# A convolution and mixture-of-experts block: another interleaving of the convolution's steps, z and the slots taken elsewhere

## The chip, the cores and the metric

The kernel runs on one core of a Trainium2 chip. Its time is the device time of one execution in microseconds. The core has five engines with queues of their own: PE (TensorE, matrix products), DVE (VectorE), ACT (ScalarE), POOL (GpSimd) and SP (which here issues DMAs). Each engine takes its instructions strictly in the order in which they are written, and waits at a semaphore until another engine or a DMA has raised it.

## The reference

Eight images of 64 channels and 16x16 pixels go through four stages, in fp32:

```python
x = x + conv0(ln_channels(x))     # deformable 3x3 convolution, silu behind it
t = t + ffn0(ln(t))               # t: the 2048 tokens; 8 experts, 2 per token, width 682
x = x + attention1(ln_channels(x))  # linear attention, 8 heads of 32
t = t + ffn1(ln(t))               # 16 experts, 2 per token, width 128
```

The convolution stage, which the change is about, computes per image

```python
y   = cv1 @ ln(x) + b
v   = y @ vp.T + vp_b
dw  = depthwise3x3(y) + dw_b
off, mask = split(dw @ om.T + om_b)        # per pixel, group (8) and tap (9)
d   = sum over taps k of mask_k * bilinear(v, pixel + tap_k + off_k)
z   = silu(batchnorm(cv2 @ (op @ d)))
x   = x + z
```

## The kernel before

The image is the unit of work of the convolution stage, n = 0 to 7. The bilinear sampling is done without a gather: weights along the columns (hats of |distance|, tile sb_hats, spread by DMA to sb_hx) enter a product on PE, and weights along the rows (sb_hy) are multiplied in afterwards on DVE.

**Preparing an image** (stream "a" in the code). PE transposes the image to tokens (x_tokens), DVE takes mean and variance and normalises (stats and norm with j = 0; POOL computes the reciprocal root of the variance, lines 1388 and 1390), PE transposes back (xn_channels) and multiplies by cv1 (line 463). ACT writes the result twice (ypad, line 780, and yrep, line 781). PE then does 12 matrix products of the depthwise convolution (line 479, three steps depthwise_row), the offsets (line 486), 32 value products (line 472, four steps value_rows, "value rows" below) and nine column products (line 499, in three groups). DVE forms sb_vbd (step values, line 1046), the low part of each group of columns (line 1071), two row distances (line 1055) and two row weights (line 1063).

**The taps** (stream "t"). An image has 9 taps times 2 halves of the pixels, 18 units. For each, PE does four products into one of two PSUM pairs ps_t (line 514), and DVE multiplies them by row weights into one of three buffers sb_prod (line 1085). For tap 0 it writes sb_acc directly. For the other 16 units POOL adds sb_prod to sb_acc (line 1351, 128x1024). sb_prod being threefold, DVE can be three products ahead of POOL, and PE two units ahead of DVE.

**After the last addition** (stream "p"). DVE reduces sb_acc to sb_dsum (sampled, line 1093), PE transposes it, ACT copies it to sb_dT, PE multiplies (z, line 528), ACT applies silu with the batch norm (line 826, in place in the PSUM bank pb), DVE adds the image (x1, line 1100), PE transposes to tokens and ACT copies them to sb_x1t (line 830). Then follow stats and norm with j = 1, both reading the bank pb, and the router: logits, top (maxima, indices and the one-hot of line 1116), hits (POOL), rank (PE and DVE), picks (POOL, line 1404), slots (a reduction on DVE at line 1133, then a copy to integers on ACT at line 847), and the scatter, four indirect DMAs issued by POOL (line 1363). The bank pb is shared by all these.

While the taps of one image run, the next image is prepared and the last one is finished. What comes when is written out by hand: streams() lists the steps of ten streams, and for each engine WEAVE is a string whose letters say from which stream the engine takes its next step. The function walk goes along the string and skips steps that the engine has no part in.

After the stage the router's tables are made (route), then expert tiles run (lines 568 to 608), then attention with the second router (gather of rows with line 1382, scatter with line 1363, per image), and the second expert stage with the final combination.

## Time and profile before

| what | us |
|---|---|
| median of three executions | 921.21 |
| lowest and highest | 918.25, 922.21 |
| the profiled execution | 918.25 |
| its span, first to last instruction | 916.4 |
| convolution stage, to the last addition on POOL | 419.5 |
| first expert stage, to the first gather | 622.6 |
| attention and second router, to the last scatter | about 773 |

The profile is of one execution. Its span is a little shorter than that execution's time, the rest lies around it. PE's work has two kinds: products (PE) and the loading of weights (PEld), which overlaps them. A line such as `L1351 POOL ...` is line 1351 of the kernel before; out<-in names the tiles that it writes and reads.

### The profile page before, as it was taken

To read this page: it belongs to the slowest core of one execution; us is meant where nothing else is said; L and a number is where in the kernel's file an instruction comes from. 1 tells how busy PE (TensorE), PEld (TensorE's weight loads), DVE (VectorE), ACT (ScalarE), POOL (GpSimd) and SP (SyncE) were. 2 spreads that over 40 slices of the span, in tenths; PEclk is the share of its full clock that TensorE was granted. 3 is DMA by queue.
4 is the path that set the end of the run, shared out by engine and by line. 5 is a ranking of instruction groups with operands and counts; after the bars stand their busy time and mean duration, and the time that the engine had idled before them with its cause. 6 is when DMAs were issued, how large, how long until landed. Compare 5 with 4: busy or idle time off the path is not lost.

```text
span 916.4 us, 10354 instructions
## 1 busy us (share of the span) xinstructions
PE 599.2 (65%) x3032; PEld 446.3 (49%) x3032; DVE 538.9 (59%) x1018; ACT 322.0 (35%) x536; POOL 465.7 (51%) x364
## 2 busy tenths in 40 slices
...
GB/s 359 145 151 80 144 58 150 167 146 171 142 163 151 168 145 68 151 0 23 153 129 160 151 159 171 147 45 15 12 30 23 30 15 33 128 129 138 100 33 37
DMA packets 67013, 101.22 MB, mean 110 GB/s; under 512 B 25742, under 2 KB 45198, under 8 KB 66958
## 3 DMA queue, kind: packets, MB, share of 16 engines
...
q8 instruction: 25, 0.41, 0.2%
...
## 4 chain that ended last, share of the span: by engine, by line
PE 32%; DVE 19%; issue 18%; POOL 13%; ACT 9%; SPq 5%; DMA 4%; POOLq 0%; DVEq 0%; ACTq 0%
DVE sb_prod L1085 6%; POOL sb_yg L1382 5%; POOL xs L1363 5%; PE ps_pa L479 4%; PE ps_t L514 4%; PE ps_c L472 3%; PE ps_t L581 2%; PE ps_pb L599 2%; DVE sb_hats L1160 2%; DVE sb_hats L1071 2%; ACT sb_hats L859 2%; PE ps_t L582 1%; PE ps_t L590 1%; PE ps_t L589 1%; PE ps_c L499 1%
## 5 line engine op out<-in xcount | busy, mean ns | idle before, releaser
L1351 POOL TENSOR_TENSOR sb_acc<-sb_acc,sb_prod 128x1024 f32<-128x1024 f32 x128 | 300.2, 2376 | 12.0 <-DVE sb_prod L1085 11.7
L1382 POOL DMA_INDIRECT sb_yg<-ys,sb_jdx x64 | 61.4, 959 | 295.3 <-DMA ys<-sb_yt 277.3
L514 PE MATMUL ps_t<-sb_vbd,sb_hx 128*128 128x256 f32 x576 | 139.9, 391 | 69.9 <-DVE sb_prod L1085 57.8
L1085 DVE TENSOR_TENSOR sb_prod<-ps_t,sb_hy 128x1024 f32<-128x1024 f32 x128 | 153.6, 1216 | 41.7 <-PE ps_t L514 31.9
L514 PEld LDWEIGHTS ps_t<-sb_vbd,sb_hx 128*128 128x128 f32 x576 | 110.1, 267 | 100.2 <-DVE sb_prod L1085 70.1
L1363 POOL DMA_INDIRECT xs<-sb_xr,sb_idx x64 | 64.4, 1007 | 25.4 <-issue 15.8
L1213 DVE TENSOR_TENSOR sb_hid<-ps_t,sb_hid 114x512 f32<-114x512 f32 x69 | 46.4, 686 | 46.3 <-ACT sb_hid L880 41.0
L499 PE MATMUL ps_c<-sb_dwT,sb_omx 128*128 128x256 f32 x144 | 53.5, 527 | 14.8 <-DVE sb_hats L1071 10.2
L880 ACT ACTIVATE sb_hid<-ps_t 114x512 f32<-114x512 f32 x69 | 41.2, 599 | 48.0 <-PE ps_t L582 47.9
L499 PEld LDWEIGHTS ps_c<-sb_dwT,sb_omx 128*128 128x128 f32 x144 | 34.9, 259 | 23.3 <-issue 17.4
L479 PE MATMUL ps_pa<-sb_ypad,sb_diag 128*64 128x256 f32 x96 | 40.8, 599 | 8.2 <-ACT sb_yrep L781 8.2
L581 PE MATMUL ps_t<-sb_hx,sb_hats 128*114 128x256 f32 x138 | 42.6, 330 | 0.0
L1388 POOL TENSOR_TENSOR sb_rs<-sb_mv,sb_epst 128x2 f32<-128x2 f32 x32 | 6.3, 197 | 67.7 <-DVE sb_mv L1018 67.5
L582 PE MATMUL ps_t<-sb_hx,sb_hats 128*114 128x256 f32 x138 | 36.6, 286 | 0.0
L589 PE MATMUL ps_t<-sb_hx,sb_hats 128*114 128x256 f32 x138 | 36.3, 284 | 0.0
L590 PE MATMUL ps_t<-sb_hx,sb_hats 128*114 128x256 f32 x138 | 36.1, 283 | 0.0
L702 PE MATMUL ps_c<-sb_wide,sb_nt 128*128 128x128 f32 x64 | 14.0, 358 | 32.2 <-DMA sb_nt<-xs 29.0
L581 PEld LDWEIGHTS ps_t<-sb_hx,sb_hats 128*114 128x114 f32 x138 | 25.0, 181 | 18.1 <-issue 13.8
...
L810 ACT ACTIVATE ps_c<-ps_c 128x768 f32<-128x768 f32 x24 | 19.1, 794 | 39.3 <-PE ps_c L499 39.3
L568 PE MATMUL ps_c<-sb_wide,sb_xt 128*128 128x128 f32 x46 | 10.0, 300 | 34.8 <-DVE sb_hx L1206 23.3
L479 PEld LDWEIGHTS ps_pa<-sb_ypad,sb_diag 128*64 128x64 f32 x96 | 19.2, 216 | 25.5 <-issue 14.7
...
## 6 DMA issues: line engine op xcount, KB each, us to landing
...
```

What stands on the lines that cost most here:

```text
L479: last = mm(pa[0:C, 0:PIX], diag[:, 2 * i + a, :], ypad[:, i:i + H, 2 * a:2 * a + W], start=(i == 0 and a == 0), stop=(i == 2 and a == 1))
L499: last = mm(cb[:, i * PIX:(i + 1) * PIX], omx[:, k * P:(k + 1) * P], dwT[n % 2][:, :], start=True, stop=True)
L514: last = mm(tb[u % 2][:, j * 256:(j + 1) * 256], hx[q % 3][:, j, o:o + P], vbd[n % 2][:, j * 256:(j + 1) * 256], start=True, stop=True)
L581: mm(d, w13[b][:, o:o + CH0], xh[b][:, :], start=True, stop=False)
L582: last = mm(d, w13[b][:, o:o + CH0], xl[b][:, :], start=False, stop=True)
L589: mm(d, w13[b][:, o:o + CH0], xh[b][:, :], start=True, stop=False)
L590: last = mm(d, w13[b][:, o:o + CH0], xl[b][:, :], start=False, stop=True)
L1085: v.tensor_tensor(o.rearrange("p (g c q) -> p g c q", g=G, q=H), tb[u % 2][:, :].rearrange("p (g c q) -> p g c q", g=G, q=H), w, ALU.mult) ...
L1213: v.tensor_tensor(h, h3[q % 2][0:CH0, :], h, ALU.mult).then_inc(s_dve_hid, 1)
L1351: g.tensor_tensor(acc[n % 2][:, t, :], acc[n % 2][:, t, :], prod[a % 3][:, :], ALU.add).then_inc(s_pool_acc, 1)
L1363: g.indirect_dma_start(out=xs, out_offset=bass.IndirectOffsetOnAxis(ap=idx[m][:, TT * n + t, z:z + 1], axis=0), in_=xr[n % 4][:, t, :], in ...
L1382: g.indirect_dma_start(out=yg[b][:, t, z, :], out_offset=None, in_=ys[0:NJT[m] * TILE, :], in_offset=bass.IndirectOffsetOnAxis(ap=jdx[m][: ...
```

## The change

It has five parts.

1. WEAVE: the five strings are written anew. For the convolution stage the steps of the streams a, t and p stand in another order on PE, ACT, DVE and POOL, and one step of SP moves. In the attention stage the steps of images 2, 4 and 6 move a few places on PE, ACT and DVE. The strings of the expert stages are the same.
2. The nine steps column of an image on PE become three steps columns of three products each.
3. The silu of z goes to a new SBUF tile sb_zT and no longer back into the bank pb, and the addition of x1 reads it there.
4. stats and norm with j = 1 read sb_x1t, no longer the bank pb.
5. The copy of the slots to integers moves from ACT to DVE, behind the reduction; semaphore counts follow.

```diff
 WEAVE = {
     "pe": """
-        aaaaaaaaaa aaaaaaaaaa atttttatat taaataaaaa ttaaatttaa atttaaatta ttttpaptap tttaaataaa aattaaattp tpaaatttaa aatttpatta
+        aaaaaaaaaa aaaaattttt atattaaata aaaattattt atttaatttt ttaaptaaap aaaaapttat ttapttptaa ptttttaatt taaataaaaa ptaptttapt
...
     "pool": """
-        ttaatttttt tttttttttt attttttptt tttttttttt aptttptttt tpsttttttt pttattttpt ttttpstttt tttpttattt tptttttpst ttttttptta
+        ttaatttttt tttttttttt atttttttpt ttttpttapt ttttttttst tttptttptp ttattttttt ttstttpttt ptpttttatt ttttttstpt ttttptptat
...
-                 ("depthwise", n), ("offsets", n), *(("value_rows", n, i) for i in range(4)), ("values", n), *column_group(n, 0), ("row_distances", n, 0), ("row_distances", n, 1), ("row_weights", n, 0),
-                 ("row_weights", n, 1), *column_group(n, 1), *column_group(n, 2)]
+                 ("depthwise", n), ("offsets", n), *(("value_rows", n, i) for i in range(4)), ("values", n), ("columns", n, 0), ("row_distances", n, 0), ("row_distances", n, 1), ("row_weights", n, 0),
+                 ("row_weights", n, 1), ("columns", n, 1), ("columns", n, 2)]
...
+        zT = sb("zT", [C, PIX])
...
@@ PE
-            def column(n, k):
-                r, i = divmod(k, TRI)
+            def columns(n, r):
                 q = NTRI * n + r
-                if k == 0:
-                    pe.wait_ge(s_act_dw, n + 1)
+                pe.wait_ge(s_act_dw, n + 1)
+                if r == 0:
                     pe.wait_ge(s_act_c, n + 1)
-                elif i == 0:
+                else:
                     pe.wait_ge(s_act_hh, 3 * q)
                     pe.wait_ge(s_dve_hl, q)
-                last = mm(cb[:, i * PIX:(i + 1) * PIX], omx[:, k * P:(k + 1) * P], dwT[n % 2][:, :], start=True, stop=True)
-                if i == TRI - 1:
-                    last.then_inc(s_pe_col, 1)
+                for i in range(TRI):
+                    k = TRI * r + i
+                    last = mm(cb[:, i * PIX:(i + 1) * PIX], omx[:, k * P:(k + 1) * P], dwT[n % 2][:, :], start=True, stop=True)
+                last.then_inc(s_pe_col, 1)
@@ ACT
-                af(pb[0:C, 0:PIX], pb[0:C, 0:PIX], ACT.Silu, scale=bns[:, 2:3], bias=bns[:, 3:4]).then_inc(s_act_z, 1)
+                af(zT[:, :], pb[0:C, 0:PIX], ACT.Silu, scale=bns[:, 2:3], bias=bns[:, 3:4]).then_inc(s_act_z, 1)
...
-            def slots(n, m):
-                act.wait_ge(s_dve_rn[m], n + 1)
-                at = slice(TT * n, TT * n + TT)
-                af(idx[m][:, at, :], slot[m][:, at, :], ACT.Copy).then_inc(s_act_ix[m], 1)
@@ DVE
-                return (tokens(pb), x2t[n % 2], x3t[:, TT * n:TT * n + TT, :])[j - 1]
+                return (x1t[:, TT * n:TT * n + TT, :], x2t[n % 2], x3t[:, TT * n:TT * n + TT, :])[j - 1]
...
-                v.tensor_tensor(x1T[:, :], xT[n % 3][:, :], pb[0:C, 0:PIX], ALU.add).then_inc(s_dve_x1, 1)
+                v.tensor_tensor(x1T[:, :], xT[n % 3][:, :], zT[:, :], ALU.add).then_inc(s_dve_x1, 1)
...
                 v.tensor_reduce(slot[m][:, at, :], pick[m][:, :, :, :], AX, ALU.add).then_inc(s_dve_rn[m], 1)
+                dve.wait_ge(s_dve_rn[m], 2 * n + 1)
+                v.tensor_copy(idx[m][:, at, :], slot[m][:, at, :]).then_inc(s_dve_rn[m], 1)
@@ POOL
-                pool.wait_ge(s_act_ix[m], n + 1)
+                pool.wait_ge(s_dve_rn[m], 2 * n + 2)
```

The new lines lie lower in number (line 514 is 510 in the changed kernel, 1085 is 1076, 1351 is 1344).

The first place is PE's queue while the taps of image 1 run and image 2 is prepared. ps_t rows are taps, L479 the depthwise products, L486 the offsets, L472 the value rows, L443 the transposes of x1, L463 cv1. Before:

```order
L514 MATMUL ps_t1<-sb_vbd1,sb_hx0 128x256 x4
L463 MATMUL ps_pa<-sb_xnT,sb_flat 128x256
L443 MATMUL ps_pb<-sb_wide,sb_x1T 128x64 x2
L514 MATMUL ps_t0<-sb_vbd1,sb_hx1 128x256 x4
L514 MATMUL ps_t1<-sb_vbd1,sb_hx1 128x256 x4
L514 MATMUL ps_t0<-sb_vbd1,sb_hx1 128x256 x4
L479 MATMUL ps_pa<-sb_ypad,sb_diag 64x256 x6
L514 MATMUL ps_t1<-sb_vbd1,sb_hx1 128x256 x4
L486 MATMUL ps_pa<-sb_omym,sb_dwT0 128x144 x2
L472 MATMUL ps_c<-sb_vp,sb_yrep 128x64 x16
L514 MATMUL ps_t0<-sb_vbd1,sb_hx1 128x256 x4
L514 MATMUL ps_t1<-sb_vbd1,sb_hx1 128x256 x4
```

With the change, from cv1 on (L459 cv1, L444 the transposes of sb_dsum, L510 taps, L475 depthwise, L524 z, L482 offsets, L468 value rows, L439 transposes):

```order
L459 MATMUL ps_pa<-sb_xnT,sb_flat 128x256
L444 MATMUL ps_pb<-sb_wide,sb_dsum 64x128 x2
L510 MATMUL ps_t1<-sb_vbd1,sb_hx0 128x256 x4
L475 MATMUL ps_pa<-sb_ypad,sb_diag 64x256 x6
L524 MATMUL ps_pb<-sb_dT,sb_opcv 64x256
L482 MATMUL ps_pa<-sb_omym,sb_dwT0 128x144 x2
L468 MATMUL ps_c<-sb_vp,sb_yrep 128x64 x16
L439 MATMUL ps_pb<-sb_wide,sb_x1T 128x64 x2
L510 MATMUL ps_t0<-sb_vbd1,sb_hx1 128x256 x4
L510 MATMUL ps_t1<-sb_vbd1,sb_hx1 128x256 x4
L496 MATMUL ps_c<-sb_dwT0,sb_omx 128x256 x3
```

Three taps stood ahead of the depthwise products and one between them and the offsets; now one stands ahead, and none until the transposes of x1 are done, and z has moved behind the depthwise products.

The second place is DVE's queue while the taps of image 5 run and image 6 is prepared. sb_prod rows are products of taps, sb_vbd is values, sb_hats columns, sb_hy row distances (x2) and row weights, sb_x1T the addition of x1, sb_st1 and sb_mv1 the stats of image 4. Before:

```order
L1100 TENSOR_TENSOR sb_x1T<-sb_xT1,ps_pb 64x256
L1012 BN_STATS sb_st1<-ps_pb 128x6 x2
L1018 BN_AGGR sb_mv1<-sb_st1 128x2 x2
L1085 TENSOR_TENSOR sb_prod2<-ps_t0,sb_hy1 128x1024
L1036 TENSOR_SCALAR sb_xr0<-ps_pb,sb_mv1,sb_rs1 128x128 x2
L1046 SCALAR_TENSOR_TENSOR sb_vbd0<-sb_vh,sb_wide,sb_vm 128x1024
L1085 TENSOR_TENSOR sb_prod0<-ps_t1,sb_hy1 128x1024
L1085 TENSOR_TENSOR sb_prod1<-ps_t0,sb_hy1 128x1024
L1071 TENSOR_TENSOR sb_hats0<-ps_c,sb_hats0 128x768
L1055 TENSOR_TENSOR sb_hy0<-ps_pa,sb_wide 128x1152 x2
L1085 TENSOR_TENSOR sb_prod2<-ps_t1,sb_hy1 128x1024
L1063 TENSOR_TENSOR sb_hy0<-sb_hy0,ps_pa 128x1152
```

With the change:

```order
L1076 TENSOR_TENSOR sb_prod2<-ps_t1,sb_hy1 128x1024
L1037 SCALAR_TENSOR_TENSOR sb_vbd0<-sb_vh,sb_wide,sb_vm 128x1024
L1091 TENSOR_TENSOR sb_x1T<-sb_xT1,sb_zT 64x256
L1062 TENSOR_TENSOR sb_hats0<-ps_c,sb_hats0 128x768
L1046 TENSOR_TENSOR sb_hy0<-ps_pa,sb_wide 128x1152 x2
L1003 BN_STATS sb_st1<-sb_x1t 128x6 x2
L1009 BN_AGGR sb_mv1<-sb_st1 128x2 x2
L1076 TENSOR_TENSOR sb_prod0<-ps_t0,sb_hy1 128x1024
L1054 TENSOR_TENSOR sb_hy0<-sb_hy0,ps_pa 128x1152 x2
L1027 TENSOR_SCALAR sb_xr0<-sb_x1t,sb_mv1,sb_rs1 128x128 x2
L1076 TENSOR_TENSOR sb_prod1<-ps_t1,sb_hy1 128x1024
L1062 TENSOR_TENSOR sb_hats1<-ps_c,sb_hats1 128x768
```

Values and columns, the row distances and now also x1 and stats stand in one run of six rows ahead of a product, and both row weights with norm ahead of the next; before, x1 and stats stood ahead of one product, norm and values ahead of the next, columns and row distances ahead of the fourth, and a product stood between the row weights.

The third place is POOL's queue in the same image. sb_acc rows are additions, sb_rs the reciprocal root, DMA the scatter. Before:

```order
L1351 TENSOR_TENSOR sb_acc1<-sb_acc1,sb_prod0 128x1024
L1351 TENSOR_TENSOR sb_acc1<-sb_acc1,sb_prod1 128x1024
L1351 TENSOR_TENSOR sb_acc1<-sb_acc1,sb_prod2 128x1024
L1351 TENSOR_TENSOR sb_acc1<-sb_acc1,sb_prod0 128x1024
L1351 TENSOR_TENSOR sb_acc1<-sb_acc1,sb_prod1 128x1024
L1388 TENSOR_TENSOR sb_rs1<-sb_mv1,sb_epst 128x2
L1390 TENSOR_TENSOR sb_rs1<-sb_rs1,sb_mhalf 128x2
L1363 DMA xs<-sb_xr3,sb_idx0 32768x128 x4
L1351 TENSOR_TENSOR sb_acc1<-sb_acc1,sb_prod2 128x1024
```

With the change:

```order
L1344 TENSOR_TENSOR sb_acc1<-sb_acc1,sb_prod2 128x1024
L1344 TENSOR_TENSOR sb_acc1<-sb_acc1,sb_prod0 128x1024
L1344 TENSOR_TENSOR sb_acc1<-sb_acc1,sb_prod1 128x1024
L1356 DMA xs<-sb_xr3,sb_idx0 32768x128 x4
L1344 TENSOR_TENSOR sb_acc1<-sb_acc1,sb_prod2 128x1024
L1381 TENSOR_TENSOR sb_rs1<-sb_mv1,sb_epst 128x2
L1383 TENSOR_TENSOR sb_rs1<-sb_rs1,sb_mhalf 128x2
L1344 TENSOR_TENSOR sb_acc1<-sb_acc1,sb_prod0 128x1024
L1344 TENSOR_TENSOR sb_acc1<-sb_acc1,sb_prod1 128x1024
L1344 TENSOR_TENSOR sb_acc1<-sb_acc1,sb_prod2 128x1024
```

Six additions of the image stood ahead of the reciprocal root and the scatter (the last five are shown); now three stand ahead of the scatter, and the reciprocal root comes one addition later.

## Rows read from the trace of the kernel before

**Rows 1.** Part 1 of the page: busy us, share of the span, instructions, per engine.

```profile
PE 599.2 (65%) x3032; PEld 446.3 (49%) x3032; DVE 538.9 (59%) x1018; ACT 322.0 (35%) x536; POOL 465.7 (51%) x364
```

**Rows 2.** Busy us by stretch: PE, PEld, DVE, ACT, POOL; then clock, DMA share, GB/s.

```profile
100.20:145.40 45.20, 36.08 (x152) 26.61 (x152) 34.53 (x43) 20.53 (x27) 40.03 (x21) 0.66 0.42 102
...
288.60:334.10 45.50, 35.97 (x165) 27.15 (x165) 37.23 (x52) 19.46 (x27) 43.56 (x27) 0.73 0.58 159
```

**Rows 3.** Part 5 of the page: count, busy us and mean ns, idle time before.

```profile
L1351 POOL TENSOR_TENSOR sb_acc<-sb_acc,sb_prod 128x1024 f32<-128x1024 f32 x128 | 300.2, 2376 | 12.0 <-DVE sb_prod L1085 11.7
```

**Rows 4.** Waits from 57.9 to 419.6 us: total us, times, longest.

```profile
POOL sb_acc L1351 <- DVE sb_prod L1085: 11.7, 10, 2.7
POOL sb_rs L1388 <- DVE sb_mv L1018: 7.5, 7, 1.5
...
DVE sb_prod L1085 <- PE ps_t L514: 31.9, 21, 4.1
DVE sb_x1T L1100 <- ACT ps_pb L826: 22.8, 7, 4.8
```

**Rows 5.** Timeline of POOL, image 1: start, us, what, in brackets idle before.

```profile
124.28 8.01 POOL L1351 TENSOR_TENSOR sb_acc<-sb_acc,sb_prod 128x1024 f32<-128x1024 f32 x3 [1.50 <-DVE sb_prod L1085]
133.47 2.38 POOL L1351 TENSOR_TENSOR sb_acc<-sb_acc,sb_prod 128x1024 f32<-128x1024 f32 x1 [1.19 <-DVE sb_prod L1085]
```

**Rows 6.** Timeline of ACT and PE, image 1's taps, image 2's preparation.

```profile
108.55 0.96 ACT L780 ACTIVATE sb_ypad<-ps_pa,sb_flat 64x256 f32<-64x256 f32 x2 [1.22 <-PE ps_pa L463]
109.52 1.96 ACT L781 ACTIVATE sb_yrep<-ps_pa,sb_flat 64x2048 f32<-64x2048 f32 x1
...
111.19 1.23 PE L514 MATMUL ps_t<-sb_vbd,sb_hx 128*128 128x256 f32 x4 [0.46 <-DVE sb_prod L1085]
112.34 5.23 PE L479 MATMUL ps_pa<-sb_ypad,sb_diag 128*64 128x256 f32 x12
...
118.73 3.68 PE L472 MATMUL ps_c<-sb_vp,sb_yrep 128*128 128x64 f32 x32
122.22 1.19 PE L514 MATMUL ps_t<-sb_vbd,sb_hx 128*128 128x256 f32 x8
```

**Rows 7.** Timeline of DVE, images 1 and 5: the steps between the products.

```profile
101.55 2.33 DVE L1093 TENSOR_REDUCE sb_dsum<-sb_acc 128x64 f32<-128x1024 f32 x2
...
307.42 1.28 DVE L1046 SCALAR_TENSOR_TENSOR sb_vbd<-sb_vh,sb_wide,sb_vm 128x1024 fp32r<-128x1024 f32 x1
...
310.88 0.94 DVE L1071 TENSOR_TENSOR sb_hats<-ps_c,sb_hats 128x768 fp32r<-128x768 f32 x1
311.75 2.61 DVE L1055 TENSOR_TENSOR sb_hy<-ps_pa,sb_wide 128x1152 f32<-128x1152 f32 x2
...
315.59 1.35 DVE L1063 TENSOR_TENSOR sb_hy<-sb_hy,ps_pa 128x1152 f32<-128x1152 f32 x1
```

**Rows 8.** Timeline of PE and POOL, image 5.

```profile
299.68 0.64 PE L528 MATMUL ps_pb<-sb_dT,sb_opcv 64*64 64x256 f32 x2
300.31 0.76 PE L486 MATMUL ps_pa<-sb_omym,sb_dwT 128*128 128x144 f32 x4
...
303.24 0.20 POOL L1388 TENSOR_TENSOR sb_rs<-sb_mv,sb_epst 128x2 f32<-128x2 f32 x1 [0.54 <-DVE sb_mv L1018]
...
309.56 16.32 POOL L1351 TENSOR_TENSOR sb_acc<-sb_acc,sb_prod 128x1024 f32<-128x1024 f32 x7
```

**Rows 9.** Lines 1116 and 1100: ns shortest/median/longest; convolution, attention, convolution.

```profile
L1116 DVE TENSOR_TENSOR sb_oh<-sb_wide,sb_ix x7: 453/1730/1753, 142.1 to 395.6; 128x32 f32<-128x32 f32 x7
...
L1116 DVE TENSOR_TENSOR sb_oh<-sb_wide,sb_ix x8: 224/225/225, 656.3 to 763.9; 128x64 f32<-128x64 f32 x8
...
L1100 DVE TENSOR_TENSOR sb_x1T<-sb_xT,ps_pb x8: 411/413/414, 107.4 to 424.8; 64x256 f32<-64x256 f32 x8
```

**Rows 10.** Waits of POOL from 620 to 775 us, the attention stage.

```profile
POOL sb_pick L1404 <- DVE sb_rank L1125: 16.8, 8, 2.4
...
POOL xs L1363 <- ACT sb_idx L847: 8.7, 8, 1.9
```

More of the change, by code:

```diff
@@ new lines @@
+        patptpattt pttttattta tatttaaapa aaaaptattp ttatptpatt tptttttttt ptpttpttpp ttptttttpp ppppxxuudd uxuduuddxd dududduxud
+        udduxddudu dduxududdu xddududdux ududduxddu dudduxudud duxddududd uxududduxd dududduxud udduxddudu dduxududdu xddududdux
+        ududduxddu dudduxudud duxddududd uxududdudu duddduddhe eeeehoeeoe ooorroohro eeeererhoe reoeooorro ohroeeeere rhoereoeoo
+        orroohroee eererhoere oeooorroor orrrxxuxdu duddxdduxd xduuxdddud dxdxuxduud ddxduxdddx uuxddduddx dxuuddddhh hhhhhh
@@ L61 @@
-        ppttpptpat taaatatata ttptattttp ttppttptpt ptpttptptt tttphppppp pxxxuuxxuu xxduuuduxx uudxxuuudu xxuudxxuuu duxxuudxxu
+        aaaaaaaaat taatattttt tttataaata tatattttaa ttaptttpta pttaaaptat atapttaapt ttaptttttp ttataaapta atapttptta pttptptata
+        ttttptttap ttaaaptaap tatptttptp tttaattatp tttptaptta aaptatatap ttptaaptat ttttpttapa aaptaaptat ptttptpttt aattattttp
+        tttapttaaa ptaaptatpt ttaptptttt ttptttptpt ptpttptptt tttphppppp pxxxuuxxuu xxduuuduxx uudxxuuudu xxuudxxuuu duxxuudxxu
@@ L107, in streams @@
             "r": tails}
-def column_group(n, r):
-    return [("column", n, TRI * r + i) for i in range(TRI)] + [("columns", n, r)]
 def routing(n, m):
@@ L325, in build @@
             "s_dve_m", "s_pe_at", "s_dve_x3"))
-        s_dve_g, s_dve_rn, s_act_ix, s_dve_rt = two("s_dve_g"), two("s_dve_rn"), two("s_act_ix"), two("s_dve_rt")
+        s_dve_g, s_dve_rn, s_dve_rt = two("s_dve_g"), two("s_dve_rn"), two("s_dve_rt")
         s_gz = two("s_gz")
@@ L749, in _ @@
             steps = {"x_tokens": x_tokens, "xn_channels": xn_channels, "cv1": cv1_product, "value_rows": value_rows, "depthwise_row": depthwise_row,
-                     "offsets": offsets, "column": column, "tap": tap, "sampled": sampled, "z": z_product, "x1": x1, "xf": xf_channels,
+                     "offsets": offsets, "columns": columns, "tap": tap, "sampled": sampled, "z": z_product, "x1": x1, "xf": xf_channels,
                      "logits": logits, "rank": rank_products, "mx": mx_channels, "up": up, "down": down, "mout": mout,
```

29 lines of the change are left out of this document (11 added, 18 removed).

## The prediction

> **What bounds the kernel now.** I read the busy shares first [rows 1]: no engine is full over the whole span, so the stages have to be read apart. Up to 419.5 us runs the convolution stage, which the change reorders. In the table by stretch, one image takes 45.5 us from 288.6 on, with POOL busy 43.6 and DVE 37.2 of them [rows 2]. A "sample" is below an image's 18 taps; tap 1,3,0 is image 1, tap 3, half 0. POOL's work is 128 additions of 2.38 us [rows 3], 2.33 back to back (seven in 16.32), and four scatters per image, 5.2 us together: from 303.24 to 309.56 lie a pair for the rsqrt, 1.1, and the scatters [rows 8]. Its idle time from the first addition to 419.6 us is 11.7 us for products and 7.5 for the mean and variance (sb_mv): 19.2 us in all [rows 4]. That is the whole prize here. DVE is no spare engine: it waits 31.9 us for PE's taps and 22.8 for the z chain (ACT, line 826) [rows 4]. So three engines are nearly level, and the order decides how often POOL runs dry. Between DVE and POOL lie three products (7.0 us of POOL's work), between PE and DVE two PSUM pairs: a stretch of PE without taps is hidden only if these are full when it begins.
>
> **The fill, sample 1.** Up to tap 1,1,0 the orders agree, but for the transposes of image 2's input, about 0.5 us of PE, now ahead of tap 0,8,1. Before, PE did taps 1,3,0 to 1,4,0, the depthwise products (5.23 us), one tap, the offsets (0.76 [rows 8]), the value rows (3.68), then two taps [rows 6]. POOL still stood 1.50 us at 122.8 and 1.19 at 132.3 [rows 5]. Now tap 1,2,1 is the last before the depthwise products, and z, offsets, value rows and x1 follow without a tap. I work it out:
> - sb_dsum ends at 104.9 (two reductions, 2.33 us [rows 7]), tap 1,1,1's product at 106.0; POOL adds it to 108.5, and 1,2,0 and 1,2,1 to 113.0.
> - ACT's yrep (1.96 us, behind ypad's 1.0) is ready at 108.0, 3 us behind cv1. PE's block is depthwise, z (0.64 [rows 8]), offsets, value rows and two small transposes: 108.0 + 5.2 + 0.6 + 0.7 + 3.7 + 0.3 = 118.5. Tap 1,3,0 takes 0.6 to 1.2 [rows 6], its product 1.2: 120.9. POOL stands 8.0 us.
> - Then DVE has values (1.3), columns (0.9), both row distances (2.6), norm and row weights (1.35 each) among its products of 1.2 [rows 7], with nothing stored: three short stops at 1,4,1, 1,6,0 and 1,7,0, 1.4 + 1.2 + 0.3 = 2.9 us. With the 4.0 us of stops before 101 us, which stay, and 2.6 at the first two products of sample 1, POOL's idle time to its last addition of sample 1 is 17.5 us, against 9.0 before. **+8.5.**
>
> **Samples 2 to 6.** T is the end of the last addition of the sample before. In sample 5 PE begins the depthwise products at T - 0.9 and ends the value rows at T + 8.3; tap 5,2,1 is multiplied at T + 10.6. Before its product of 5,3,0 DVE must now do values, x1, columns, both row distances and stats: 1.3 + 0.4 + 0.9 + 2.6 + 0.6, with a wait for ACT's columns to T + 13.7. So stats ends at T + 17.7 and 5,3,0 at T + 18.8. POOL has finished three additions (7.0), the scatter (5.2) and 5,2,1 by T + 14.5: it waits 3.2 us for stats. Both row weights stand before 5,3,1, which comes at T + 23.7 where it is due at 21.2: 2.5 more. With 0.3 at the router's one-hot that is 6.0 us, against 0.54 before the rsqrt of the same image in the old order [rows 8]. The old order had six additions, then the scatter, and afterwards seven additions in one piece of 16.3 us [rows 8], since DVE was nearly three products ahead when the row distances came.
>
> The same walk gives, new against old: sample 2 4.1 to 5.1, sample 3 2.0 to 0.4, sample 4 3.1 to 1.5, sample 6 2.0 to 1.5, sample 7 1.0 to 1.1. Each new one is for taps at PE's faster rate behind the block (about 0.6 us); at 1.2 us a tap, as ahead of the block [rows 6], they are some 2 us longer. Sum from sample 2 on: 18.2 - 10.2 = **+8.0.**
>
> **z and x1 in SBUF, stats and norm from x1t.** The activation keeps its price. DVE's x1 add read PSUM and one SBUF tile and took 0.41 us each time [rows 9]. Now both inputs lie in SBUF. The one-hot (line 1116) has two SBUF inputs as well: 1.73 us in the median beside POOL's additions, 0.225 for a tile twice as large in the attention stage, where POOL issues DMAs [rows 9]. I take that as the row nearest to the new add: it costs 0 to 1.5 us more in each of seven samples, and norm and the cast of the slots 0 to 1.5 each. In samples 2 to 6, where DVE is late, what it loses reaches POOL in part: bounds 0 and +15, value **+3** (0.6 us a sample).
>
> The page SBUF — State Buffer of the Trainium skill, section "Who interferes with whom", says that a DVE instruction with two SBUF inputs contends with a GpSimd instruction that reads SBUF, and that a tensor_reduce doesn't. The one-hot's two durations [rows 9] agree. By that rule the x1 add waits for an addition in progress; by the idea that the operand's memory is indifferent this term were 0 and the sum 3 us lower.
>
> **Slots on DVE.** ACT loses 16 small steps, DVE gains a cast of 128x4 behind its reduction. In the convolution ACT isn't the bound: nothing. In attention, POOL waits for it 8.7 us over eight scatters and 16.8 for the ranks [rows 10]. One hop less is some 0.2 us for each of eight; the mixing product now stands ahead of the rank products on PE for images 2, 4 and 6, about 0.5 each where DVE stood waiting for it before it could reduce the slots. Against it, queries and keys of these images come 2 us later on PE, behind the rank products, with POOL's scatter (5.2 us) as cover. Bounds -5 and +4, value **-2**. The merged column steps change nothing: the three products were neighbours in the old order too. SP gets one columns step ahead of two loads; they are due tens of microseconds later. The expert stages keep their order.
>
> **Sum.** The profiled execution took 918.25 us, its span is 916.4. 918.25 + 8.5 + 8.0 + 3 - 2 = 935.75, so 936. The median of the three runs is 3 us above the profiled one; against it the same change would read 939. I keep 936.
>
> **Rivals.**
> - *The late feed is cheaper than I reckon* (within 0.5%). If after sample 1 POOL never stops again, the 10.2 us of old stops after it go: 918.25 + 8.5 - 10.2 - 2 = 914.5, and with half of my stops 918 to 925. For it: the x1 chain, which made POOL wait 7.5 us, now starts two products earlier. Against: DVE is busy 82% of the time already [rows 2], and its heavy steps now come with few products stored. Chance 0.17.
> - *Faster by over 0.5%*: it needs the block in sample 1 hidden too, that is PE at the depthwise products some 6 us earlier than 108, or products stored that the ring has no room for. Then 19.2 us of stops fall to the four of the start: 918.25 - 15.2 - 2 = 901; half of it 910. Chance 0.07.
> - *The port decides*: x1, norm and cast each wait for an addition in progress, 1.5 us apiece, and taps run at 1.2 us. It decides once DVE has no more slack, which its 8 us per sample suggest. 936 + 12 + 8 = 956, half of it 946. Chance 0.2.
> - *The change doesn't do what it says*: the chain of x1 is freed from the PSUM bank pb, but the transposes and logits still use pb in turn, so nothing starts earlier for it. That is in the sum already.
>
> The forecast itself, 926 to 946, has 0.56.
>
> **How the numbers follow.** About 0.5% is what a measurement here can tell from no change. Slower than that, over 925.8 (from the median of 921.2): 0.76, of them some 0.1 above 952. Within 0.5%: 0.17. Faster: 0.07. The range for 8 in 10 is 917 to 952.
>
> **What would show it.** Right: POOL's idle time before its additions and its rsqrt in the convolution stage rises from 19 to 35 us or more; a stop of 6 to 9 us stands in sample 1, at about 113; a wait of some 3 us for sb_mv in sample 5; the last addition ends near 438 rather than 419.5; the x1 add takes over 0.41 us. The attention stage from the first gather to the last scatter is 2 us shorter. Wrong: one piece of seven additions in each sample, stops under 3 us in sample 1, or a last addition before 422. If the clock granted in the convolution stage differs from the 0.66 to 0.73 of its stretches [rows 2], the tap rates that I used fall with it.

## The result and the profile after

The changed kernel takes 950.16 us in the median of four executions (948.73 to 952.11), the kernel before 920.25 in as many (918.25 to 922.21): 1.0326 times the time, 95% interval 1.0295 to 1.0358, 30 us more. The forecast had 936, range 917 to 952; 950 is inside the range, near its upper end, and outside the 926 to 946 that had the largest chance. The profiled execution took 949.5 us, its span is 947.7.

Parts 1 and 5 of the page after: busy us per engine, then two groups (count, busy us and mean ns, idle time before).

```profile
PE 606.0 (64%) x3032; PEld 447.6 (47%) x3032; DVE 559.3 (59%) x1034; ACT 318.0 (34%) x520; POOL 465.9 (49%) x364
...
L1344 POOL TENSOR_TENSOR sb_acc<-sb_acc,sb_prod 128x1024 f32<-128x1024 f32 x128 | 301.0, 2377 | 36.3 <-DVE sb_prod L1076 35.6
...
L1076 DVE TENSOR_TENSOR sb_prod<-ps_t,sb_hy 128x1024 f32<-128x1024 f32 x128 | 153.8, 1215 | 61.0 <-PE ps_t L510 49.0
```

An addition costs what it did [rows 3]; its idle time has tripled. DVE has 20.4 us more work than before [rows 1].

Waits from the first to the last addition (59.8 to 454.2 us) of POOL and of DVE: total us, times, longest.

```profile
POOL sb_acc L1344 <- DVE sb_prod L1076: 35.6, 25, 8.0
POOL sb_rs L1381 <- DVE sb_mv L1009: 7.7, 3, 4.3
POOL sb_pick L1397 <- DVE sb_rank L1116: 6.0, 5, 1.7
...
POOL sb_hit L1390 <- DVE sb_oh L1107: 2.2, 2, 1.2
...
DVE sb_prod L1076 <- PE ps_t L510: 49.0, 26, 7.1
DVE sb_x1T L1091 <- ACT sb_zT L822: 13.5, 3, 7.8
```

Against [rows 4]: POOL waits 51.5 us in place of 19.2, and two kinds are new, for the rank and for the one-hot. DVE waits 49.0 us for taps in place of 31.9. The clock granted to PE, the column behind the five busy times below, hardly moved: 0.69 in the stage before, 0.68 now.

```profile
57.90:419.45 361.55, 274.10 (x1202) 207.02 (x1202) 278.82 (x368) 137.73 (x190) 335.09 (x188) 0.69 0.48 125
```

```profile
59.70:454.15 394.45, 280.91 (x1202) 211.51 (x1202) 297.62 (x376) 136.00 (x183) 335.20 (x188) 0.68 0.44 115
```

The last addition ends at 454.1, where it ended at 419.5: 34.6 us later. About 1.9 of it stands ahead of the first addition; in the 14 profiles of this case that addition starts between 56.9 and 60.1 us, with either order. Read from the ends of each image's last addition, the samples are longer than before by 11.0 us (1), 1.9, 2.9, 3.5, 9.3 (5), 2.2 and 1.5 (7). Behind the last addition the changed kernel is 3 us quicker in these two profiles. From the start of the first gather (654.8) to the start of the last scatter (802.4) it takes 147.6 us, before 149.1.

POOL's timeline, image 1 and image 5: start, us, what, in brackets idle before.

```profile
123.30 2.36 POOL L1344 TENSOR_TENSOR sb_acc<-sb_acc,sb_prod 128x1024 f32<-128x1024 f32 x1 [7.97 <-DVE sb_prod L1076]
127.36 0.20 POOL L1381 TENSOR_TENSOR sb_rs<-sb_mv,sb_epst 128x2 f32<-128x2 f32 x1 [1.71 <-DVE sb_mv L1009]
...
322.81 3.33 POOL L1344 TENSOR_TENSOR sb_acc<-sb_acc,sb_prod 128x1024 f32<-128x1024 f32 x1 [0.73 <-DVE sb_prod L1076]
...
330.44 0.20 POOL L1381 TENSOR_TENSOR sb_rs<-sb_mv,sb_epst 128x2 f32<-128x2 f32 x1 [4.29 <-DVE sb_mv L1009]
...
336.38 4.67 POOL L1344 TENSOR_TENSOR sb_acc<-sb_acc,sb_prod 128x1024 f32<-128x1024 f32 x2 [2.47 <-DVE sb_prod L1076]
...
342.30 2.38 POOL L1344 TENSOR_TENSOR sb_acc<-sb_acc,sb_prod 128x1024 f32<-128x1024 f32 x1 [0.91 <-DVE sb_prod L1076]
```

In image 1 stands the stop that was forecast at 8.0 us: 7.97. In image 5 the three seen by the forecast (3.2, 2.5, 0.3) are 4.29, 2.47 and 0.91, and 0.73 and 0.63 come besides.

The timeline of PE and DVE at both places.

```profile
110.80 5.38 PE L475 MATMUL ps_pa<-sb_ypad,sb_diag 128*64 128x256 f32 x12 [1.24 <-ACT sb_yrep L777]
...
117.34 3.68 PE L468 MATMUL ps_c<-sb_vp,sb_yrep 128*128 128x64 f32 x32
...
118.60 0.42 DVE L1091 TENSOR_TENSOR sb_x1T<-sb_xT,sb_zT 64x256 f32<-64x256 f32 x1 [7.78 <-ACT sb_zT L822]
...
121.21 1.21 PE L510 MATMUL ps_t<-sb_vbd,sb_hx 128*128 128x256 f32 x8
...
321.51 1.22 DVE L1076 TENSOR_TENSOR sb_prod<-ps_t,sb_hy 128x1024 f32<-128x1024 f32 x1 [7.08 <-PE ps_t L510]
...
323.86 2.56 DVE L1091 TENSOR_TENSOR sb_x1T<-sb_xT,sb_zT 64x256 f32<-64x256 f32 x1
```

PE is without a tap from 109.6, where the tap before ends, to 121.2, and DVE stands for 7.78 and then 2.98 us. In image 5 DVE stands 7.08 us behind the same block (4.1 was the longest before [rows 4]), and then the x1 add takes 2.56 us, up to the end of POOL's addition at 326.1. That addition took 3.33 us: it had begun while DVE's values (322.66 to 323.94, inputs in SBUF) were running.

Lines 1091, 1027 and 1126: ns shortest/median/longest.

```profile
L1091 DVE TENSOR_TENSOR sb_x1T<-sb_xT,sb_zT x8: 409/456/2562, 118.6 to 459.4; 64x256 f32<-64x256 f32 x8
...
L1027 DVE TENSOR_SCALAR sb_xr<-sb_x1t,sb_mv,sb_rs x16: 333/385/2378, 132.8 to 465.6; 128x128 f32<-128x128 f32 x16
...
L1126 DVE CAST sb_idx<-sb_slot x16: 169/170/1614, 152.3 to 798.1; 128x4 uint32<-128x4 f32 x16
```

Inside the convolution stage the x1 adds take 5.7 us together (2.9 before), the norms 12.4 (5.1), the new casts 7.8.

### The profile page after: what moved, and what is told of

Same layout as the page of the kernel before. It is cut to its first block, busy times and chain, and to the rows that moved or that the text cites. A ratio compares the mean times of both kernels' runs of the same rounds, so it can differ in the third digit from the quotient of the medians.

```text
span 947.7 us, 10354 instructions
## 1 busy us (share of the span) xinstructions
PE 606.0 (64%) x3032; PEld 447.6 (47%) x3032; DVE 559.3 (59%) x1034; ACT 318.0 (34%) x520; POOL 465.9 (49%) x364
## 4 chain that ended last, share of the span: by engine, by line
POOL 25%; PE 24%; issue 21%; DVE 11%; ACT 9%; SPq 6%; DMA 4%; POOLq 0%; DVEq 0%; ACTq 0%
POOL sb_acc L1344 12%; POOL sb_yg L1375 5%; POOL xs L1356 5%; PE ps_pa L475 3%; PE ps_t L510 3%; PE ps_c L468 2%; PE ps_t L577 2%; PE ps_pb L595 2%; DVE sb_hats L1153 2%; DVE sb_prod L1076 2%; ACT sb_hats L850 2%; POOL sb_rs L1383 1%; PE ps_t L578 1%; SPq L406 1%; SPq L405 1%
## 5 line engine op out<-in xcount | busy, mean ns | idle before, releaser
L510 PE MATMUL ps_t<-sb_vbd,sb_hx 128*128 128x256 f32 x576 | 143.6, 396 | 76.9 <-DVE sb_prod L1076 71.5
L510 PEld LDWEIGHTS ps_t<-sb_vbd,sb_hx 128*128 128x128 f32 x576 | 112.2, 272 | 109.0 <-DVE sb_prod L1076 73.9
L496 PE MATMUL ps_c<-sb_dwT,sb_omx 128*128 128x256 f32 x144 | 55.8, 545 | 15.0 <-DVE sb_hats L1062 11.6
L496 PEld LDWEIGHTS ps_c<-sb_dwT,sb_omx 128*128 128x128 f32 x144 | 37.0, 274 | 25.0 <-issue 18.7
L475 PE MATMUL ps_pa<-sb_ypad,sb_diag 128*64 128x256 f32 x96 | 36.1, 552 | 5.7 <-ACT sb_yrep L777 5.7
L698 PE MATMUL ps_c<-sb_wide,sb_nt 128*128 128x128 f32 x64 | 15.3, 384 | 29.3 <-DMA sb_nt<-xs 28.1
L468 PE MATMUL ps_c<-sb_vp,sb_yrep 128*128 128x64 f32 x256 | 29.4, 273 | 0.0
```

The costliest lines, as they stand in the source:

```text
L468: last = mm(cb[:, r * C:(r + 1) * C], yrep[:, r * P:(r + 1) * P], vp[:, :], start=True, stop=True)
L475: last = mm(pa[0:C, 0:PIX], diag[:, 2 * i + a, :], ypad[:, i:i + H, 2 * a:2 * a + W], start=(i == 0 and a == 0), stop=(i == 2 and a == 1))
L496: last = mm(cb[:, i * PIX:(i + 1) * PIX], omx[:, k * P:(k + 1) * P], dwT[n % 2][:, :], start=True, stop=True)
L510: last = mm(tb[u % 2][:, j * 256:(j + 1) * 256], hx[q % 3][:, j, o:o + P], vbd[n % 2][:, j * 256:(j + 1) * 256], start=True, stop=True)
```

## The experiments

Theory A: the new order makes the loss. Theory B: the new places of the operands make it, because an operation of DVE with inputs in SBUF waits for a running addition. The table gives the median time, the ratio to the kernel before in the same series of runs with its interval, and from the profile the us from the first to the last addition (the start of the last, plus 2.35), DVE's busy time and its wait for taps within it, and POOL's idle time within it. The stage figures are of one execution each. How far one execution can stray is seen where all 14 kernels take the same steps: from the convolution's last scatter to the first gather they take 177.0 to 181.4 us.

| kernel | us | ratio | stage | DVE busy | DVE waits for taps | POOL idle |
|---|---|---|---|---|---|---|
| before | 920 | | 361.6 | 278.8 | 31.9 | 26.5 |
| changed | 950.2 | 1.0326 (1.0295 to 1.0358) | 394.5 | 297.6 | 49.0 | 59.3 |
| e1 | 930.8 | 1.0124 (1.0100 to 1.0148) | 373.4 | 300.9 | 30.7 | 36.8 |
| e2 | 945.9 | 1.0288 (1.0270 to 1.0307) | 389.4 | 290.3 | 50.2 | 54.1 |
| e3 | 949.7 | 1.0327 (1.0311 to 1.0343) | 389.1 | 292.4 | 48.0 | 54.1 |
| e4 | 946.2 | 1.0291 (1.0278 to 1.0304) | 390.2 | 296.5 | 48.8 | 54.9 |
| e5 | 954.2 | 1.0388 (1.0356 to 1.0419) | 399.6 | 302.3 | 52.4 | 63.6 |
| e6 | 928.0 | 1.0109 (1.0081 to 1.0138) | 369.8 | 286.9 | 31.2 | 34.4 |
| e7 | 921.4 | 1.0032 (1.0010 to 1.0053) | 364.8 | 284.6 | 26.1 | 29.5 |
| e8 | 918.9 | 1.0020 (0.9995 to 1.0045) | 362.2 | 275.7 | 33.1 | 24.7 |
| e9 | 960.0 | 1.0443 (1.0421 to 1.0464) | 403.1 | 303.9 | 48.5 | 67.5 |
| e10 | 919.0 | 0.9994 (0.9976 to 1.0012) | 361.1 | 286.0 | 29.6 | 25.9 |
| e11 | 922.7 | 1.0032 (1.0017 to 1.0047) | 365.3 | 288.1 | 29.3 | 48.2 |
| e12 | 959.6 | 1.0432 (1.0400 to 1.0464) | 402.1 | 303.8 | 46.1 | 66.6 |

### Order against places: e1, e2, e3

e1 is the kernel before with parts 3 to 5 of the diff; ACT's step slots does nothing there.

> The kernel before with its own order of steps, but with parts 3 to 5 of the change: z in its own tile, stats and norm from sb_x1t, the copy of the slots on DVE. Theory A (the order makes the loss; the places of the operands matter only where DVE is late): the old order has products stored, so the time stays within 3 us of the kernel before, 918 to 924, and the last addition ends by 423. Theory B (the places make most of it: in the changed kernel norm took 13.0 us where it took 5.8, the x1 add 6.2 where it took 3.3, the new copy 9.4, because each can wait for an addition of POOL): POOL adds in pieces of 16 us here, so they wait as often, and the time is 932 or more.

e2 and e3 are the changed kernel; e2 with all of this, e3 with the first hunk alone:

```diff
-                return (x1t[:, TT * n:TT * n + TT, :], x2t[n % 2], x3t[:, TT * n:TT * n + TT, :])[j - 1]
+                return (tokens(pb), x2t[n % 2], x3t[:, TT * n:TT * n + TT, :])[j - 1]
...
-                af(zT[:, :], pb[0:C, 0:PIX], ACT.Silu, scale=bns[:, 2:3], bias=bns[:, 3:4]).then_inc(s_act_z, 1)
+                af(pb[0:C, 0:PIX], pb[0:C, 0:PIX], ACT.Silu, scale=bns[:, 2:3], bias=bns[:, 3:4]).then_inc(s_act_z, 1)
...
-                v.tensor_tensor(x1T[:, :], xT[n % 3][:, :], zT[:, :], ALU.add).then_inc(s_dve_x1, 1)
+                v.tensor_tensor(x1T[:, :], xT[n % 3][:, :], pb[0:C, 0:PIX], ALU.add).then_inc(s_dve_x1, 1)
```

> The changed kernel with parts 3 and 4 undone: z stays in the bank pb, and x1, stats and norm read the bank. Only the copy of the slots on DVE and the new order are left. Theory A: the stops in sample 1 (7.97 us) and sample 5 (4.29, 2.47) are those of the order; 2 us of the stop in sample 5 and 3 to 4 us of sample 2 go with the x1 add of 2.56 us and the two norms of 4.55; 943 to 949. Theory B: the 10.1 us that norm and the x1 add have gained on DVE come back whole on POOL: 940 or less.

> The changed kernel with part 4 alone undone: stats and norm read the bank pb, the x1 add still reads sb_zT. Theory A: 945 to 950, sample 2 shorter by 2 to 4 us, nothing else. Theory B: norm holds 7.2 of the 10.1 us that DVE has lost, so 943 or less. Either way the norm of a sample takes 0.72 us for its two halves again, as before, and never 4.5.

The durations of lines 1027 and 1091 in e2, ns.

```profile
L1027 DVE TENSOR_SCALAR sb_xr<-ps_pb,sb_mv,sb_rs x16: 400/403/409, 129.6 to 459.1; 128x128 f32<-128x128 f32 x16
...
L1091 DVE TENSOR_TENSOR sb_x1T<-sb_xT,ps_pb x8: 402/409/414, 115.4 to 452.8; 64x256 f32<-64x256 f32 x8
```

With PSUM inputs both are even again, and only 4.3 us of the 30 come back (3.5 by the ratios, whose intervals overlap). The order, with the slots on DVE, holds 26 us. For the changed kernel theory A holds. In the old order it does not: there the same places cost 11 us, my 918 to 924 for e1 was wrong, and the 930.8 lies below theory B's 932 too.

How the 4 us divide between the x1 add and the norm stays open, because the two measures disagree. By the medians e3 lies with the changed kernel (949.7 against 950.2) and 3.8 us above e2 (the intervals of e2 and e3 are apart), so that the x1 add would hold it all. By the stage column e3 lies with e2 (389.1 and 389.4) and 5.4 us below the changed kernel, so that the norm would. In the profiles the 5.0 us by which e3's span exceeds e2's lie outside the stage: its first addition comes 2.0 us later, and 3.3 us more follow the last one. Inside, the norm leaves a plain mark: sample 7 is 38.5 us in e2 and e3, and 41.4 in the changed kernel, e4, e9 and e12, whose norm reads SBUF. The 2.56 us of the x1 add in image 5 leave none, since sample 5 is 54.9 us in the changed kernel and 54.8 in e2. Sample 2 of e3 was to be shorter by 2 to 4 us and is so by 1.0.

### What the places cost in the old order: e6, e7, e10

Parts 3, 4 and 5 alone, on the kernel before; the lines are those of the diff ahead of the prediction.

> The kernel before with part 3 alone: z goes to its own tile and the x1 add reads it there. With parts 3 to 5 together the old order took 11 us more, and the x1 add 10.9 us instead of 3.3. If DVE's lost time reaches POOL in proportion (the three grew by 7.6, 6.3 and 7.9 us), this part costs 3 to 5 us: 923 to 925. If it is a matter of the place, the x1 add costs most, since POOL waits for the mean and variance two steps behind it: each us lost is lost whole, 6 to 8 us, 926 to 928.

> The kernel before with part 4 alone: stats and norm read sb_x1t. In proportion, 6.3 of 21.8 us on DVE, it costs 3 us: 921 to 924. By place: nothing on POOL waits for norm in the additions' path (only transposes and the scatter much later), so under 1.5 us: 919 to 921.5. That norm in SBUF takes either 0.6 us for its two halves or over 2 us, by whether an addition is running, holds either way.

> The kernel before with part 5 alone: the copy of the slots to integers on DVE. From the runs with parts 3 to 5 together (+11.1 us), part 3 alone (+9.3) and part 4 alone (+2.7) it should come to -1 us. The forecast had -2 for it and the order of the attention stage together. DVE's copy waits for additions in the convolution (1.2 us each), in attention POOL's wait for sb_idx falls from 8.7 to some 7.2 us. 917 to 920.5.

The x1 add of e6, the norm of e7 and the cast of e10, ns.

```profile
L1101 DVE TENSOR_TENSOR sb_x1T<-sb_xT,sb_zT x8: 493/1201/2361, 106.7 to 432.0; 64x256 f32<-64x256 f32 x8
```

```profile
L1036 DVE TENSOR_SCALAR sb_xr<-sb_x1t,sb_mv,sb_rs x16: 336/341/2383, 114.2 to 433.6; 128x128 f32<-128x128 f32 x16
```

```profile
L1133 DVE CAST sb_idx<-sb_slot x16: 170/170/1507, 154.0 to 763.9; 128x4 uint32<-128x4 f32 x16
```

Waits in the stage of e6 (POOL) and of e10 (DVE).

```profile
POOL sb_acc L1352 <- DVE sb_prod L1086: 15.3, 14, 2.7
POOL sb_rs L1389 <- DVE sb_mv L1019: 11.7, 7, 2.0
```

```profile
DVE sb_x1T L1098 <- ACT ps_pb L826: 17.6, 7, 4.0
```

By the ratios x1 costs 10 us, norm 3, the cast nothing; the sum, 12.4, is that of e1 (11.4) within the intervals. The stage says the same: 8.2, 3.2 and -0.5 us. Yet inside the stage DVE's busy time for them grew by nearly the same: 7.3, 6.2 and 7.4 us. So it is the place that decides. The traces show how, though no run moved one of these steps by itself: the cast fills time in which DVE would have waited for z (that wait falls from 22.8 to 17.6 us), while POOL waits for the mean and variance two steps behind x1 (7.5 us of waits become 11.7, and those for products 11.7 become 15.3). A lost microsecond can also bring another: in sample 3 of e6 x1 takes 2.36 us, the values come just after POOL's scatter instead of beside it, take 3.43 us instead of 1.28, and the sample is 4.8 us longer. The median of x1 is 1.20 us here and 0.46 in the changed kernel: POOL is adding at each of the seven x1 adds of the stage in e6, and at four in the changed kernel; at the others it is idle behind PE's block or at its scatter. Norm costs time only in the last sample (42.6 us instead of 39.8); in sample 1 it waits nearly as long (1.47 and 2.38 us for its halves, 2.28 and 2.38 in the last) and the sample is no longer than before. Its 921.4 us lie in both expected ranges, but the reading by place had it cost under 1.5 us.

### The block without taps in image 1: e4

```diff
 PE:   ... tap 1,2,1
+      tap 1,3,0
       depthwise_row x3
+      tap 1,3,1
       z, offsets, value_rows x4, x1
-      tap 1,3,0, tap 1,3,1
 DVE:  ... tap 1,2,1
-      x1, tap 1,3,0, values, stats, tap 1,3,1
+      tap 1,3,0, tap 1,3,1, x1, values, stats
 POOL: (the reciprocal root goes from behind tap 1,3,0 to behind 1,3,1)
```

> The changed kernel with two taps moved in image 1: on PE tap 1,3,0 stands ahead of the depthwise products and 1,3,1 behind them, on DVE both products stand ahead of the x1 add, on POOL the reciprocal root behind 1,3,1. Theory A: the stop of 7.97 us that ends at 123.3 comes from the 10.4 us in which PE does depthwise, z, offsets and value rows without a tap. With two products more it falls to 3.5 us or less; the time falls by 3 to 5 us, to 945 to 947. Theory B, or one by which the time is only passed on to the next stop behind values and row distances: the stop falls, but the last addition of sample 1 ends at 157 or later instead of 158.5, and the time is 949 to 951.

POOL's timeline of e4 there.

```profile
105.97 11.79 POOL L1344 TENSOR_TENSOR sb_acc<-sb_acc,sb_prod 128x1024 f32<-128x1024 f32 x5 [1.53 <-DVE sb_prod L1076]
121.72 0.19 POOL L1381 TENSOR_TENSOR sb_rs<-sb_mv,sb_epst 128x2 f32<-128x2 f32 x1 [3.97 <-DVE sb_mv L1009]
...
128.11 7.15 POOL L1344 TENSOR_TENSOR sb_acc<-sb_acc,sb_prod 128x1024 f32<-128x1024 f32 x3 [2.92 <-DVE sb_prod L1076]
```

Five additions in one piece, and the 7.97 us stop is gone. In place of it and of the two stops behind it, 7.97, 1.71 and 1.55 us in the changed kernel, stand 3.97 for the mean and variance and 2.92 for a product: 6.9 us in place of 11.2. The sample takes 52.1 us instead of 56.2, and the kernel 4.0 less. Theory A's figure held, though what was left of the stop did not fall as low as its 3.5.

### Edits at POOL's other waits: e5, e8, e9

e5: the pick two additions later and the slots three products later, images 0 to 6.

> The changed kernel with POOL's pick of images 0 to 6 two additions later, and the slots on DVE three products later. In the changed order one or two additions lie between hits and pick of an image (five in the kernel before, for images 1 to 4), and POOL waits 6.0 us for sb_rank in five of seven samples. Theory A (the round trip over PE and DVE is too short for the pick, a part of the order's loss that the prediction left out): these waits vanish, the time falls by 4 to 6 us, to 944 to 946. Rival: DVE is late there anyway, and the next product takes over the wait; 949 to 951.

e8: on the kernel before, images 1 to 5.

```diff
 POOL: tap n+1,3,1
-      reciprocal root of n, scatter of n-1
+      scatter of n-1, reciprocal root of n
 DVE:  (norm of n behind the product of tap n+1,5,0 instead of behind 4,0 or 3,1)
```

> The kernel before with a small change of its order: for images 1 to 5 POOL does the scatter of the image before ahead of the reciprocal root, and norm on DVE stands behind the product of tap 5,0. It is the opposite of what the change does to the wait for sb_mv. If POOL's additions bound the stage, the waits of 1.43, 0.38, 1.48, 0.54 and 1.52 us for sb_mv vanish under the scatter: 5.3 us less, 914 to 915.5. Rival: norm, now later, holds up the transposes on PE and with them the taps; then the product stops of POOL grow by as much, 919 to 921.

e9: on the changed kernel, images 2 to 6.

```diff
 DVE:  columns
+      tap (2,3,1; 3,4,1; 4,5,0; 5,3,0; 6,4,1)
       row_distances x2, with x1, norm or stats
-      the same tap
       row_weights
```

> The changed kernel with one product of a tap moved on DVE in images 2 to 6: it stands ahead of the two row distances, no longer behind them; for images 2, 4 and 5 POOL's reciprocal root follows one addition later. Theory A (bursts of DVE's small steps between two products make the stops that end at 178.2, 182.3, 238.0, 288.9, 330.4, 336.4 and 391.5, 14.9 us together): the product arrives 3 to 4 us earlier where ps_t is ready, half of these stops goes, the time falls by 5 to 8 us, to 942 to 945. Rival: ps_t is not ready either, since PE comes out of its block late, or the stop moves to the next product, as with the later pick; 948 to 952.

POOL's waits of e5 from 59.8 to 464 us; none for the rank is left there in the convolution.

```profile
POOL sb_acc L1344 <- DVE sb_prod L1076: 39.3, 26, 7.9
POOL sb_rs L1381 <- DVE sb_mv L1009: 14.0, 8, 4.3
```

DVE in image 3 of e9, and the stop on POOL that follows.

```profile
231.33 1.21 DVE L1076 TENSOR_TENSOR sb_prod<-ps_t,sb_hy 128x1024 f32<-128x1024 f32 x1
232.46 2.61 DVE L1046 TENSOR_TENSOR sb_hy<-ps_pa,sb_wide 128x1152 f32<-128x1152 f32 x2
...
238.54 1.35 DVE L1054 TENSOR_TENSOR sb_hy<-sb_hy,ps_pa 128x1152 f32<-128x1152 f32 x1 [0.89 <-ACT sb_hy L800]
239.82 0.60 DVE L1027 TENSOR_SCALAR sb_xr<-sb_x1t,sb_mv,sb_rs 128x128 f32<-128x128 f32 x2
240.33 1.22 DVE L1076 TENSOR_TENSOR sb_prod<-ps_t,sb_hy 128x1024 f32<-128x1024 f32 x1
...
241.62 4.66 POOL L1344 TENSOR_TENSOR sb_acc<-sb_acc,sb_prod 128x1024 f32<-128x1024 f32 x2 [4.17 <-DVE sb_prod L1076]
```

The first expectation missed in all three. In e5 the 6.0 us of waits for the rank are gone, and 6.3 more for the mean and variance and 3.7 more for products have come: the kernel is 4 us slower (954.2 against 950.2; the intervals of the two ratios just overlap), where the rival had no change. Its expectation counts five additions between hits and pick in the kernel before; there are four for images 1 to 4. In e8 the waits for the mean and variance go from 7.5 to 2.4, those for products from 11.7 to 14.6, and the time stays, as its rival said. In e9 I had taken the product away from between distances and weights, so that 7.8 us pass between two products (1.6 of them DVE's waits for ACT), more than the 7.0 us that three stored ones last. The stop grew from 1.56 to 4.17, and the kernel by 10 us. This is the burst mechanism of the forecast, met by accident: a longer run of steps without a product gives a longer stop.

### Work taken off POOL: e11

```diff
-ADDS = UNITS - TT
+ADDS = UNITS - TT - 1
...
+                elif (k, t) == (K - 1, TT - 1):
+                    o = last8[:, :]
...
+                    v.tensor_reduce(dlast[:, :], last8[:, :].rearrange("p (c r) -> p c r", r=H), AX, ALU.add)
...
-                to_channels(pb, dsum).then_inc(s_pe_dt, 1)
+                mm(pb[0:C, 0:P], dsum[:, 0, :], ident[:, :], start=True, stop=True)
+                mm(pb[0:C, P:PIX], dsum[:, 1, :], ident[:, :], start=True, stop=False)
+                mm(pb[0:C, P:PIX], dlast[:, :], ident[:, :], start=False, stop=True).then_inc(s_pe_dt, 1)
```

> The kernel before with one of the 16 additions of an image taken off POOL: the product of tap 8,1 goes to a tile of its own, DVE reduces it (tensor_reduce, 1.2 us), and PE adds it in PSUM behind the transpose. If POOL's additions bound the stage, each image is shorter by 2.38 us less what DVE's 1.2 us more put in their place: 8 x 2.38 = 19 us at most, 900; I expect half, 906 to 912. Rival: DVE and PE are as full as POOL, the new reduction costs what the addition gave; 917 to 921. What bounded the stage would then not be POOL, and the prediction's bookkeeping of POOL's stops would be the wrong measure.

The page of e11: busy us per engine, and the additions.

```profile
PE 603.6 (66%) x3064; PEld 455.2 (49%) x3064; DVE 548.5 (60%) x1026; ACT 322.2 (35%) x536; POOL 447.5 (49%) x356
...
L1362 POOL TENSOR_TENSOR sb_acc<-sb_acc,sb_prod 128x1024 f32<-128x1024 f32 x120 | 281.8, 2379 | 22.4 <-DVE sb_prod L1091 22.1
```

POOL has 18 us less to do and waits 22 us more; DVE has 9.3 us more in the stage, and the stage is 3.7 us longer. The time, 922.7, is close to the rival's 917 to 921. POOL's additions alone do not bound it: half their price on DVE weighs as much. The run took work off one engine and put work on another, so it does not tell whether DVE alone is the bound.

### Taps in every block: e12

e4, and in images 2 to 6 the two taps behind the block moved between the value rows (behind rows 0 and 2), with the second product ahead of values on DVE; in images 4 and 5 the reciprocal root and one or two later products follow.

> The changed kernel with the edit of image 1 (946.2 us) carried to images 2 to 6: on PE two taps stand between the value rows, and on DVE the second of their products stands ahead of the values, so that DVE has products to make while PE works on its block of 10 us; in images 4 and 5 the reciprocal root and one or two later products follow. Three edits so far changed POOL's work or POOL's waits and gained nothing (an addition less per image, an earlier root, a later pick), and the x1 add, 7.6 us longer on DVE, cost 9.3. Theory C: it is DVE's time that counts; it stands idle 6.5 to 7.1 us per image for the first tap behind PE's block, and each product of 1.2 us made in that gap shortens the image by as much. Two products in five images: 6 to 12 us less than 946.2, 934 to 940. Rival: DVE's idle time is passed on to the steps behind the value rows, which come later by 0.7 us per tap; 944 to 948.

DVE's waits of e12 from 57 to 462 us, and its values, ns.

```profile
DVE sb_prod L1076 <- PE ps_t L510: 46.1, 30, 6.4
DVE sb_vbd L1037 <- ACT sb_vh L789: 12.5, 6, 2.9
...
L1037 DVE SCALAR_TENSOR_TENSOR sb_vbd<-sb_vh,sb_wide,sb_vm x8: 1284/1894/5880, 34.7 to 379.8; 128x1024 fp32r<-128x1024 f32 x8
```

Theory C and its rival both missed: 13 us slower than e4. The products came earlier, but DVE's wait for taps fell by under 3 us against e4, the values now wait 12.5 us for ACT, which stands behind the later value rows, and then take 20.6 us in seven images in place of 12.2, one of them 5.88. What fills DVE's gap also keeps POOL adding: the values of 5.88 us began at 379.75 and ended at 385.6, a microsecond behind the second of two additions (379.88 to 384.54).

No kernel tried is faster than the kernel before beyond its interval; e10 and e8 equal it.

## Why the forecast was right and wrong

**The sign and its mechanism** were right: slower, by a stretch of PE without taps and by bursts of DVE's steps with few products stored. e2 shows that 26 of the 30 us are the order's. e4 shows the stretch at work in sample 1, and e9 that a longer burst makes a longer stop. The size was not right: +17.5 forecast, +30 measured.

**The fill, sample 1: +8.5, measured +10.3.** Start-up aside, POOL's idle time from its first addition to the last of sample 1 is 19.3 us, forecast 17.5, against 9.0 before. The stop of 8.0 us was 7.97, though from 115.3 and not 113, of which 1.9 us are the later first addition; e4 shows its cause. Missed were 1.71 us for the mean and variance.

**Samples 2 to 7: +8.0, measured +18 with the old places (e2), +21 in the changed kernel.** This is the step that failed, in size. Its shape was right: e2 differs from the kernel before by -0.3, +3.6, +4.5, +9.2, +2.4 and -1.3 us in samples 2 to 7, where the forecast had -1.0, +1.6, +1.6, +5.5, +0.5, -0.1. The walk left out two waits of the new order, which e2 has as well. One addition lies between POOL's hits and its pick for images 1 to 6, where there were four for images 1 to 4. And the product behind the router's maxima and one-hot comes 0.91 us late in samples 1 and 3 to 6, where I had 0.3 in sample 5 alone. POOL's waits in e2:

```profile
POOL sb_acc L1344 <- DVE sb_prod L1076: 33.2, 21, 7.3
POOL sb_rs L1381 <- DVE sb_mv L1009: 8.1, 4, 3.7
POOL sb_pick L1397 <- DVE sb_rank L1116: 4.9, 5, 1.6
```

In samples 2 to 7 they add up to 28.5 us, where the walk had 18.2. Of the 10.3 us between, 4.9 are the waits for the rank and 3.3 the late product. That says where the stops stand, and not what they would give back: e5 shows that the first cannot be had back by moving the pick; POOL's waits are in part only the place where DVE's lateness is seen.

**"19.2 us, that is the whole prize"** was wrong as a statement of the bound. e11 takes 18 us of additions off POOL, for 9.3 us more on DVE, and gains nothing; e8 takes 5 us of waits away, gets 3 back elsewhere, and gains nothing. "Three engines nearly level" was the better half of that paragraph. Which loop sets an image's 45.5 us stays open: no kernel was run that takes time off DVE alone.

**z, x1, stats, norm: +3, measured +4** in the changed order (e2 against the changed kernel), within the bounds 0 to 15. The price of a single step was right in kind and a little low: norm and cast waited up to 2.0 and 1.4 us, the x1 add up to 2.2, where 1.5 was the most. Which of x1 and norm costs the 4 us is open, as said at e3. What the cast costs in the changed order no run shows. In the old order the same two parts cost 13 (10 in e6, 3 in e7), so that the term depended on the order far more than the +3 allowed for.

On this the page SBUF — State Buffer of the Trainium skill, section "Who interferes with whom", says that a DVE instruction with two SBUF inputs contends with a GpSimd instruction that reads SBUF. The x1 add agrees: 2.56 us in image 5, to the end of the addition, and 0.41 from PSUM in e2. The same section says that cast and tensor_scalar can enter modes that use both ports, and can then contend too. The trace agrees: 0.17 us for the cast alone and up to 1.61 beside additions, 0.33 for half a norm and up to 2.38, and never over 0.41 from PSUM.

**Slots on DVE and the attention order: -2, measured some -1.5, within the spread.** Behind the last addition the span is 493.5 us, 496.9 before; with the slots on DVE in either order it is 495.4 in the median of nine profiles (493.5 to 498.2), with the slots on ACT 496.9 in the median of five (495.6 to 498.1). From gather to scatter the changed kernel is 1.5 us shorter; the seven profiles with the new attention order give 147.6 to 149.5 us there, the seven with the old one 148.7 to 150.3. e10 alone is -0.6 us within its interval of -2.2 to +1.1. So a gain of 1 to 2 us fits and is not shown.

**The merged column steps and SP's move: 0.** Nothing in the trace speaks against it.

**The rivals.** "The port decides" named a range in which the time fell, 946 to 956, but not its cause: with x1 and norm back on PSUM (e2) 26 of the 30 us remain. With the old order (e1) the places are what costs, 11 us.

**What would show it.** POOL's waits for products and for the mean and variance: 43.3 us, as said (35 or more). The last addition at 454.1 rather than 438: that is where the missing 16 us are. The granted clock, 0.68 in the stage against 0.69, does not explain them.
